# Seven adding scatters put off into the tail in place of five, and six places for the weights in place of three

**Trace summary.** The page is one execution under the profiler, slowest core; times in us unless marked ns, Lnnn a source line. Parts: engine busy times, 40 slices in busy tenths (PEclk is TensorE's granted clock), DMA queues, the critical chain, the costliest instruction groups (busy, mean ns, idle before and its releaser), DMA issues. The chain is left out here.

```text
span 753.3 us, 15904 instructions
## 1 busy us (share of the span) xinstructions
PE 672.4 (89%) x4820; PEld 633.4 (84%) x4820; DVE 474.8 (63%) x2570; ACT 247.5 (33%) x750; POOL 518.6 (69%) x524
## 2 busy tenths in 40 slices
PE   0486999999998999998998999999999998999990
PEld 0376899999988999988998899989899998899990
DVE  7987867775685576557557656856655675776110
ACT  3842133333332242332324223323332332344340
POOL 7777777777777777777777777777777775422222
PEclk9999899999999999999999999999999999999995
DMA  9899875677667566756756766676676667576631
GB/s 293 291 349 335 295 244 172 197 232 218 190 182 247 166 200 229 234 175 184 245 169 193 237 219 191 181 252 209 209 248 197 210 186 211 159 215 213 181 87 24
DMA packets 59082, 159.49 MB, mean 212 GB/s; under 512 B 10928, under 2 KB 36784, under 8 KB 50928
## 3 DMA queue, kind: packets, MB, share of 16 engines
q1 hardware_dynamic: 29856, 93.17, 36.2%
q0 software_dynamic: 29136, 65.23, 31.6%
HBM read 136.80 MB, written 21.56 MB: 210 GB/s over the span
## 5 line engine op out<-in xcount | busy, mean ns | idle before, releaser
L348 POOL DMA_INDIRECT G<-tab,idx x368 | 353.4, 960 | 113.8 <-issue 111.2
L942 ACT ACTIVATE hid_t<-ps_h,wx 128x128 f32<-128x128 f32 x440 | 125.5, 368 | 335.9 <-PE ps_h L1166 335.9
L1091 PE MATMUL ps_agg<-S,G 128*128 128x128 f32 x1568 | 199.1, 285 | 20.5 <-DMA G<-tab,idx 17.0
L1091 PEld LDWEIGHTS ps_agg<-S,G 128*128 128x128 f32 x1568 | 190.2, 200 | 24.9 <-DMA G<-tab,idx 20.9
L1166 PE MATMUL ps_h<-xe_t,wx 128*128 128x128 f32 x1760 | 207.2, 276 | 0.1
L1166 PEld LDWEIGHTS ps_h<-xe_t,wx 128*128 128x128 f32 x1760 | 203.5, 192 | 2.8 <-issue 1.1
L1183 PE MATMUL ps_o<-w_sb,hid_t 128*128 x880 | 199.5, 380 | 0.2
L1183 PEld LDWEIGHTS ps_o<-w_sb,hid_t 128*128 128x128 f32 x880 | 163.2, 191 | 21.2 <-issue 1.3
L546 DVE TENSOR_SCALAR S<-iota_f,rel,wgt_sb 128x128 f32<-128x128 f32 x392 | 123.7, 362 | 0.0
L403 POOL DMA_INDIRECT out<-y,y_idx x50 | 80.6, 1613 | 61.4 <-DMA out<-xs,y_idx 19.2
L788 DVE TENSOR_TENSOR y<-ps_o,wx 128x256 f32<-128x256 f32 x50 | 21.2, 425 | 122.1 <-PE ps_o L1183 122.0
(11 more groups left out here) (130 smaller groups left out, 609.5 us busy)
## 6 DMA issues: line engine op xcount, KB each, us to landing
wx<-W1x SPq DMA_DIRECT2D x55, 1158.0 KB, 5.8
w_sb<-W SPq DMA_DIRECT2D x8, 1024.0 KB, 15.9
xe<-buckets SPq DMA_DIRECT2D x55, 129.0 KB
G<-tab,idx POOLq DMA_INDIRECT x368
xs<-x SPq DMA_DIRECT2D x5, 640.0 KB, 10.6
tab<-wx SPq DMA_DIRECT2D x5, 640.0 KB, 7.1
out<-xs SPq DMA_DIRECT2D x25, 128.0 KB
buckets<-pad SPq DMA_DIRECT2D x8, 129.0 KB, 16.9
```

Of the source, the lines that this page charges most:

```text
L348: pool.indirect_dma_start(out=to, out_offset=None, in_=rows, in_offset=bass.IndirectOffsetOnAxis(ap=at, axis=0)).then_inc(done, 16)
L942: act.activation(hid_t[:, (k * KH + j) * P:(k * KH + j + 1) * P], ps_h[:, j // 4, j % 4 * P:(j % 4 + 1) * P], ACT.Gelu, bias=wx[:, w * WX ...
L1091: last = pe.matmul(ps_agg[:, g % 2, d * P:(d + 1) * P], G[:, s * D + d * P:s * D + (d + 1) * P], S[:, s * P:(s + 1) * P], start=(k == 0 an ...
```

**Starting point.**

| what | value |
|---|---|
| median time of 3 runs | 756.66 us |
| the profiled execution, and its span | 754.88 us, 753.3 us |
| TensorE (PE) busy | 672.4 us, 89% |
| GpSimd (POOL) busy | 518.6 us, 69% |
| VectorE (DVE), ScalarE (ACT) busy | 474.8 us, 247.5 us |
| gathers from `tab` | 368, mean 960 ns |
| scatters that add to `out` | 50 from `y` (mean 1613 ns), 5 from `xs` (mean 1578 ns) |
| loads of weights into `wx` | 55 of 1158 KB, median 5.8 us to landing |
| mean granted TensorE clock | 0.976 of full speed |

**Task.**

```python
def gnn(x, src, dst, w, w_nbr, w_own, bias):          # x is the layer norm of the rows
    msgs = w[:, None] * (x @ w_nbr)[src]
    return segment_sum(msgs, dst, N) + x @ w_own + bias

def ffn(xt, Wr, br, ln_g, ln_b, W1, b1, W2, b2):      # xt is the layer norm of the rows
    probs = softmax(xt @ Wr + br)
    top_p, top_idx = top_k(probs, 2)
    weights = top_p / top_p.sum(-1)
    xn = layernorm(xt)
    xe = xn * ln_g[e] + ln_b[e]
    h = gelu(xe @ W1[e] + b1[e])
    y = h @ W2[e] + b2[e]                             # for each expert e
    return sum over the 2 experts of weights * y

x = x + gnn(layernorm(x), ...)
x = x + ffn(layernorm(x), ...)
```

**Patch.** Two more tiles, 13 and 17, join `LATE`: their results go to `xs`, and their scatters into the tail's order. From tile 45 (`WIDE`) on the weights have six places: two in the ring `G` (free once the last group of edges is summed), one in `xs` behind the late results, and the three of `wx`. Each load waits for the last reader of its place. The ring of loaded bucket rows (`xe`) has seven places in place of four.

```diff
--- before.py
+++ after.py
@@ -63,13 +63,16 @@
     MT = EARLY + (LEFT + 2 * P + LEFT) // P
     TRASH = NROW
     PAD_AT = E * BUCKET
-    NW, NX, NY = 3, 4, 4
+    NW, NX, NY = 3, 7, 4
+    NB = 6
     NA = 6
     OWN = NT - NA
-    LATE = [FIRST - 7, FIRST - 5, 21, 25, 29]
+    LATE = [FIRST - 7, FIRST - 5, 21, 25, 29, 13, 17]
     TAIL = [FIRST - 3, LATE[0], FIRST - 2, FIRST - 1, LATE[1]]
     ADDS = ([a for a in range(FIRST - 3) if a not in LATE] + TAIL + list(range(FIRST, FIRST + 4))
-            + [LATE[2], FIRST + 4, LATE[3], FIRST + 5, LATE[4]] + list(range(FIRST + 6, MT)))
+            + [LATE[2], LATE[5], FIRST + 4, LATE[3], LATE[6], FIRST + 5, LATE[4]] + list(range(FIRST + 6, MT)))
+    WIDE = FIRST + 2
+    assert 2 * WX <= RING * CG * D and (len(LATE) * D + (NB - NW - 2) * WX) <= (NT - 1) * D
     assert FIRST + 6 <= SURE and NG == 2 * NT - 1 and KD == 2 and NT == TG * NTG and WX == AT_B2 + D and NTG * TG * D <= NW * WX
     assert FRONT + N <= NROW and NROW + P <= BUCKET and EARLY <= SURE and MT > SURE
 
@@ -86,6 +89,15 @@
     def enough(a):
 
         return min((a if a <= 2 * (THIRD - LEAD) + 1 else a - 1) // 2 + LEAD - 2, NT - 1)
+
+    def home_of(a):
+
+        return a % NW if a < WIDE else [*range(NW, NB), *((WIDE + k) % NW for k in range(NW))][(a - WIDE) % NB]
+
+    def loads_of(a):
+
+        same = [b for b in range(a) if home_of(b) == home_of(a)]
+        return len(same) + 1, same[-1] if same else None
 
     ctx = ExitStack()
     with ctx:
@@ -194,7 +206,7 @@
             sem("rank_done"), sem("rank_taken"), sem("place_ready"), sem("in_bucket"))
         tile_ready, pads_ready, pads_out = sem("tile_ready"), sem("pads_ready"), sem("pads_out")
         trash_out = sem("trash_out")
-        w_in = [sem(f"w_in{k}") for k in range(NW)]
+        w_in = [sem(f"w_in{k}") for k in range(NB)]
         xe_in = [sem(f"xe_in{k}") for k in range(NX)]
         m_tr, m_xt, m_h, m_g, m_o, m_yb, m_y, m_sum = (
             sem("m_tr"), sem("m_xt"), sem("m_h"), sem("m_g"), sem("m_o"), sem("m_yb"), sem("m_y"), sem("m_sum"))
@@ -205,6 +217,16 @@
 
         x_v = x.rearrange("(g t p) d -> g p t d", g=NTG, p=P)
         xn_v = tab.rearrange("(g t p) d -> g p t d", g=NTG, p=P)
+
+        def weights_of(a, lo, hi):
+
+            k = home_of(a)
+            if k < NW:
+                return wx[:, k * WX + lo:k * WX + hi]
+            if k < NW + 2:
+                return G[:, (k - NW) * WX + lo:(k - NW) * WX + hi]
+            at = len(LATE) * D + (k - NW - 2) * WX
+            return xs[:, at + lo:at + hi]
 
         def outputs_of(a):
 
@@ -247,11 +269,18 @@
             def weights(a):
                 sp.wait_ge(tile_ready, a + 1)
                 e = sp.value_load(tile_e[0:1, a:a + 1], min_val=0, max_val=E - 1)
-                if a >= NW:
-                    sp.wait_ge(m_yb, a - NW + 1)
-                elif (a + 1) * WX > OWN * D:
-                    sp.wait_ge(ahead_tr, NA)
-                sp.dma_start(wx[:, a % NW * WX:(a % NW + 1) * WX], W1x[ds(e * P, P), :]).then_inc(w_in[a % NW], 16)
+                k, before = home_of(a), loads_of(a)[1]
+                if before is not None:
+                    sp.wait_ge(m_yb, before + 1)
+                elif k < NW:
+                    if (a + 1) * WX > OWN * D:
+                        sp.wait_ge(ahead_tr, NA)
+                elif k < NW + 2:
+                    sp.wait_ge(group_done, NG)
+                else:
+                    sp.wait_ge(z_ready, NT - 1)
+                    sp.wait_ge(x1_out, 16 * (NT - 1))
+                sp.dma_start(weights_of(a, 0, WX), W1x[ds(e * P, P), :]).then_inc(w_in[k], 16)
 
             def tokens(a):
                 sp.wait_ge(tile_ready, a + 1)
@@ -778,14 +807,13 @@
                 after(m)
 
             def rows_back(a):
-                w = a % NW
                 at, back = outputs_of(a), xe[:, a % NX * ROW:(a % NX + 1) * ROW]
                 dve.wait_ge(m_o, a + 1)
                 if a in LATE:
                     dve.wait_ge(x1_out, 16 * (LATE.index(a) + 1))
                 elif a >= NY and a - NY not in LATE:
                     dve.wait_ge(m_sum, 16 * added(a - NY))
-                dve.tensor_tensor(at, ps_o[:, 0, 0:D], wx[:, w * WX + AT_B2:(w + 1) * WX], ALU.add).then_inc(m_yb, 1)
+                dve.tensor_tensor(at, ps_o[:, 0, 0:D], weights_of(a, AT_B2, WX), ALU.add).then_inc(m_yb, 1)
                 dve.tensor_copy(y_idx[:, a:a + 1], back[:, D:D + 1])
                 dve.wait_ge(m_yb, a + 1)
                 dve.tensor_scalar(at, at, back[:, D + 1:D + 2], is_new[:, a:a + 1], ALU.mult, ALU.mult).then_inc(m_y, 1)
@@ -921,19 +949,19 @@
                 act.activation(th[:, :], gap[:, :], ACT.Tanh, scale=0.5).then_inc(th_ready, 1)
 
             def scaled(a):
-                w, k = a % NW, a % 2
+                k = a % 2
                 act.wait_ge(m_tr, a + 1)
-                act.wait_ge(w_in[w], 16 * (a // NW + 1))
+                act.wait_ge(w_in[home_of(a)], 16 * loads_of(a)[0])
                 if a >= 2:
                     act.wait_ge(m_h, 2 * (a - 1))
                 for d in range(KD):
                     last = act.activation(xe_t[:, (k * KD + d) * P:(k * KD + d + 1) * P], ps_t[:, 0, d * P:(d + 1) * P],
-                                          ACT.Identity, bias=wx[:, w * WX + AT_B + d:w * WX + AT_B + d + 1],
-                                          scale=wx[:, w * WX + AT_G + d:w * WX + AT_G + d + 1])
+                                          ACT.Identity, bias=weights_of(a, AT_B + d, AT_B + d + 1),
+                                          scale=weights_of(a, AT_G + d, AT_G + d + 1))
                 last.then_inc(m_xt, 1)
 
             def gelu(a):
-                w, k = a % NW, a % 2
+                k = a % 2
                 if a >= 2:
                     act.wait_ge(m_o, a - 1)
                 for j in range(KH):
@@ -941,7 +969,7 @@
                         act.wait_ge(m_h, 2 * a + j // 4 + 1)
                     act.activation(hid_t[:, (k * KH + j) * P:(k * KH + j + 1) * P],
                                    ps_h[:, j // 4, j % 4 * P:(j % 4 + 1) * P], ACT.Gelu,
-                                   bias=wx[:, w * WX + AT_B1 + j:w * WX + AT_B1 + j + 1]).then_inc(m_g, 1)
+                                   bias=weights_of(a, AT_B1 + j, AT_B1 + j + 1)).then_inc(m_g, 1)
 
             for g in range(RING):
                 act.wait_ge(raw_stat, g + 1)
@@ -1153,17 +1181,17 @@
                 last.then_inc(m_tr, 1)
 
             def layer1(a):
-                w, k = a % NW, a % 2
+                k = a % 2
                 if a == 0:
                     pe.wait_ge(ahead_added, 4)
-                pe.wait_ge(w_in[w], 16 * (a // NW + 1))
+                pe.wait_ge(w_in[home_of(a)], 16 * loads_of(a)[0])
                 pe.wait_ge(m_xt, a + 1)
                 for j in range(KH):
                     if a and j % 4 == 0:
                         pe.wait_ge(m_g, KH * (a - 1) + j + 4)
                     for d in range(KD):
-                        at = w * WX + d * H + j * P
-                        last = pe.matmul(ps_h[:, j // 4, j % 4 * P:(j % 4 + 1) * P], wx[:, at:at + P],
+                        at = d * H + j * P
+                        last = pe.matmul(ps_h[:, j // 4, j % 4 * P:(j % 4 + 1) * P], weights_of(a, at, at + P),
                                          xe_t[:, (k * KD + d) * P:(k * KD + d + 1) * P],
                                          start=(d == 0), stop=(d == KD - 1))
                     if j % 4 == 3:
```

**Estimate beforehand.** GpSimd's indirect transfers bound the main stretch to about 640 us, then the chain of adding scatters sets the end. Terms -3.6 - 7.2 + 9.4 + 1 = -0.4 us, leaned to -1.2 us: 755.4 us, between 750.5 and 760.5 us.

**Effect.** The edit hardly moved the run time (+0.50%).

| | before | after |
|---|---|---|
| median time of 5 runs | 756.66 us (755.23 to 757.40) | 759.88 us (758.39 to 762.15) |
| ratio after to before | | 1.0050, 95% interval 1.0029 to 1.0071 |
| profiled execution and its span | 754.88 us, 753.3 us | 762.15 us, 760.5 us |

The kernel became slower: by 3.2 us between the medians, and by 0.50%, some 3.8 us, by the ratio, which is estimated from the runs for itself and isn't the quotient of the medians. They show where time went; what a part is worth is taken from ratios, each of them to runs of before taken along with that kernel, and turned into us with some 757 us.

A forecast was written before the change was run, and what follows sets the result against it.

The forecast's parts named there:

- What sets the end: Tail: the adding scatters, one after another, set the end, not TensorE; the last starts over 8 us after its rows are ready.
- The lead of the main stretch: Main stretch: without two scatters the last gather comes 3.9 us sooner, and the tail starts 3.6 us earlier.
- Two more steps in the tail: Tail's scatter chain: the two scatters put off add two steps at 4.7 us each, 9.4 us.
- The earlier end of the loads: Tail: six places let loads end near 695 us; three 7.1 us steps become 4.7 us steps, 7.2 us back.
- The burst: Tail's start: early loads come in a burst of four, slowing scatters of 660 to 685 us by about 1 us in sum.
- 7.1 us for a step beside loads: Scatter chain before the change: from 692.25 to 720.78 us, beside loads, four steps take 28.5 us, 7.1 us each.
- strongest way to the other side: Tail: scatters beside the burst take 7.1 us or more, those behind start 5 us late, 760 us; slower at all: 0.36.

**Why the prediction was wrong.**

The kernel became slower because two more adding scatters stand in the tail's serial chain, which sets the end. That alone costs 7 to 8 us net. The six places give only 3 to 4 us of it back, because their loads come in a burst that stretches the scatters beside it. These are the kernels that separate the two:

| kernel | scatters put off | weights | ratio to before |
|---|---|---|---|
| the change | seven | six places, loads in a burst | 1.0050 |
| putting off alone | seven | three places | 1.0106 |
| places alone | five | six places, loads in a burst | 0.9956 |
| the change, one load at a time | seven | six places | 0.9942 |

Putting off makes the kernel slower by 1.06% (8.0 us) with three places and by 0.94% (7.1 us) with six. The places make it faster by 0.44% (3.3 us) with five scatters put off and by 0.56% (4.2 us) with seven; with the burst taken out they make it faster by 1.64% (12 us). Each ratio has an interval of 0.2 to 0.3% to either side, so each of these differences is good to some 2 to 3 us. The kernels with six places also have the ring of seven for bucket rows, whose part no run shows. The forecast, term by term, where a step is the time from the start of one scatter to the start of the next:

1. **What sets the end** was right: the last scatter started at 744.2 us before and 751.3 us after, 8 us behind the rows of the last tile in the first and 14 us in the second. In all kernels that add every tile the span ended 9.1 to 9.2 us behind the start of the last scatter.
2. **The lead of the main stretch**, forecast as 3.6 us at the tail's start, was right for the main stretch: the last node tile's product started 4.2 us sooner, and with the putting off alone tile 43's scatter kept 3.9 us of it. In the change itself only 2.2 us were left there, see the last paragraph of this section. By the times, two scatters fewer in the main stretch are worth about 3.2 us, within the noise.
3. **Two more steps in the tail**, forecast as 9.4 us, were right: with the two scatters left out altogether the kernel took 752.6 us, ratio 0.9914 to before against 1.0050, some 10 us. So the putting off was a loss by itself, about 10 us paid for about 3 us. The forecast had this too, 9.4 us against 3.6 us; it expected the places to make up for it.
4. **The earlier end of the loads**, forecast as 7.2 us back from three shorter steps, was right in kind and too small. Ten steps that took 59.0 us before take 46.7 us with six places and five late scatters, 12.3 us less. In the change the twelve steps take 57.6 us, 4.8 us each, so ten of them 11.0 us less than before. The five steps before from 685.18 us on all took about 7 us, not three of them.
5. **The burst was mis-sized, and that is the step that failed.** It was forecast as "about 1 us in sum beyond slack". The steps beside it took 9.6, 9.4 and 9.0 us, where those in the same places of the chain before took 4.5, 6.5 and 6.7 us: 10.3 us more. Issuing each load only when the one before had landed took some 8 us off the kernel after (755.0 us, ratio 0.9942) and made it faster than before. With the first-layer weights left out of the loads of tiles 47 to 54, and places and order as they were, the same three steps took 6.0, 4.5 and 4.6 us and the kernel 747.6 us: it is the bytes of the loads that stretch the scatters.

With the terms as the two traces have them, the sum is -2.2 us of lead, +10.7 us beside the burst, -11.0 us from the ten steps behind it and +9.6 us for two more steps: +7.1 us, the difference of the last scatters' starts. With 8 us for the burst and nothing else changed the forecast's own sum is +6.6 us; measured were 3.2 us between the medians, mainly since the return of the places was forecast 4 us too small.

The prediction gives no working for its 1 us. Even its own 7.1 us for a step beside loads would have made 21.3 us of the three steps that took 17.7 us before, 3.6 us more. And that 7.1 us was itself read beside one load in flight at a time, with the DMA engines busy for 63% of the stretch from 675 to 695 us; the rows of the kernel before held no price for several at once. The prediction named the burst as its strongest way to the other side, with steps of 7.1 us or more and 760 us, and that is what came (759.9 us). That the number fits so closely is partly luck: the burst cost more than the 5 us of delay named there, and the return was larger too. The range, up to 760.5 us, holds the median, while the direction was missed.

The Trainium skill, in "DMA: Bandwidth & Descriptors", section "Queues, rings and completion order", says that each DMA engine takes turns between its queues, a packet at a time. In the kernel after the profile lists two queues at work from 660 to 720 us, a hardware one with 10.54 MB, which are the loads of weights and of bucket rows, and a software one with 1.31 MB, which are ten scatters. By this rule a scatter is slowed for as long as load packets are there to take turns with, and the traces fit it: 9 us a step where the engines were busy all the time (share 1.04, 403 GB/s), 5.5 to 7.5 us where the same loads came one at a time (0.66 to 0.84, 210 to 277 GB/s), and 4.4 to 4.7 us mostly where nothing was loading. That turns are taken by packets is shown by no run here.

The burst has a smaller forerunner, which took half of the lead. In the kernel after, the scatter of tile 38 started at 656.0 us, 11.6 us behind the one before it, where it was 7.2 us before. The first two loads into the new places (641.6 and 645.2 us) run beside it, 3.6 us apart. In the other three kernels with these two loads 3.4 to 4.3 us apart the same step took 9.8 to 11.2 us; with one load at a time, where they are 7.9 us apart, and with three places it took 7.4 us. So it goes with the spacing of the loads. What GpSimd waits for last there stays open: the DMA engines were idle in the last 1.5 us ahead of 656.0 us, and the profile names no releaser; in the kernel before they were idle ahead of this scatter too, for the last 0.8 us.

**What to carry to other kernels.**

Work moved off a busy engine pays only where it doesn't land on the chain that sets the end: here 1.6 us saved per scatter cost about 5 us there, because a step of a serial chain costs its landing too, not only the engine's busy time. Deeper buffering changes when transfers collide, not only when they are ready; if a serial chain of small transfers runs beside, try to pace the loads (a wait for the load before) and keep the depth, which took some 8 us off here. A price read beside one load in flight is no bound for several.

**What the runs showed of the hardware.**

An adding scatter of 128 rows of 1 KB took mostly 4.4 to 4.7 us a step while no load ran, of which GpSimd was busy for 1.55 us, and up to 10.0 us beside queued loads of 1158 KB (from 665.02 to 675.03 us in the kernel with the two scatters left out). In the burst of the kernel after the DMA engines moved 403 GB/s over 10 us.

In the kernel after, TensorE stood idle for 2.52 us for a place in `y`, and its next 16 matmuls took 5.40 us where they take 3.62 us else. These are TensorE's timeline and then two windows of GpSimd with TensorE's granted clock as the number behind the count:

```profile
723.06 5.40 PE L1211 MATMUL ps_o<-w_sb,hid_t 128*128 x16 [2.52 <-DVE y L816]
```

```profile
725.00:730.00 5.00, 1.55 (x1) 0.73 0.30 29
730.00:740.00 10.00, 3.30 (x2) 1.00 0.30 38
```

A mean of 0.73 of 2.4 GHz means that the clock stood at the lower level, 1.2 GHz, for about half of these 5 us, behind a pause of 2.5 us. With seven late scatters and three places a pause of 1.98 us had the same 5.40 us behind it. Neither lay on the path that set the end, which was the scatters' chain in both.
